# Two of four token chunks of the first layer projected inside the attention steps, and the second modulation inside the first maximum blocks

## The chip, the cores and the metric

One core of one Trainium2 chip runs the whole kernel. The metric is the device time of one execution in microseconds; the time before is the median of three executions. All times below come from these runs or from one profiled execution, whose own device time stands beside its span.

## What is computed

Two transformer layers over 2048 tokens of width 256, 16 heads of 16. Each layer first makes six vectors from a small conditioning vector (the modulation), then runs attention and a feed-forward part:

```python
mod = (_silu(c) @ wmod).reshape(1, 6, 1, -1)
sa, ca, ga, sb, cb, gb = ...                  # shifts, scales, gates
ga = (2 * (ga >= 0) - 1) * jnp.maximum(jnp.abs(ga), 0.25)
h = _layernorm(x) * (1 + ca) + sa
x = x + ga * attention(h)
h = _layernorm(x) * (1 + cb) + sb
x = x + gb * ffn(h)
```

The first layer's attention is causal, with a linear decay added to the scores, and its projections and scores are

```python
S = jnp.einsum('hid,hjd->hij', K, Q) * SCALE
S = jnp.where(delta < 0, -jnp.inf, S) + decay
C = jax.nn.softmax(S, axis=-1)
attn = jnp.einsum('hij,hjd->hid', C, V)
```

The second layer's attention is full, and its feed-forward part is a mixture of experts. The change touches the first layer's beginning alone.

## The kernel before

Tokens are worked in four **chunks** of 512. A hand-written list of items, the *walk*, gives one order for all engines: every engine goes through the whole walk and takes its own share of each item, in order, and semaphores tie the shares together. So an item put between two others stands in line between them on every engine that has a share of it.

Items of a chunk of layer 0 (line numbers are those of the profile):

- `st` and `nm`: layer-norm statistics (VectorE L1505, L1513), the reciprocal root on GpSimd (L827, L830), the normed rows (VectorE L1529).
- `ln`: eight transposes on TensorE (L1007), then two ScalarE copies into `hT` with shift and scale (L1317).
- `qk` side 0 (row side) and side 1 (key side): eight fp32 matmuls of 512 columns (L1019), a high fp16 part on ScalarE (L1334), a low part on VectorE (L1538), then two stores per side to DRAM (`parts`, SP queue, L706).
- `keys`: six loads of the split keys back from DRAM (L733), which wait for the stores to land. `rows`: the row-side operands of one unit (L715, L721).
- `v`: sixteen fp32 matmuls (L1040) and one bias addition on VectorE (L1546).
- `xb`: the output bias added to `x` on GpSimd (L843).

`mod` is one layer's modulation: 8 matmuls of 256 columns and 32 of one column (L984, L989), then three VectorE steps (L1477 to L1481). `mr` makes the second layer's shift rows (L997, L1486, L1487). `gates` is four VectorE instructions (L1491 to L1494).

Before the change the walk runs `prologue_walk` first: all four chunks, both modulations and both gate computations. Then `attention_walk(0)` runs.

Attention is cut into 16 **units** (four chunks of queries by four groups of four heads), and a unit into **steps**, one per 128 keys: 4 steps in units 0 to 3, 8 in units 4 to 7, 12 in 8 to 11, 16 in 12 to 15. A step has scores `sc` (TensorE L1095), exponentials (ScalarE L1347) and `pv` (TensorE L1120). The softmax needs a row maximum ahead of the scores: `max` blocks (TensorE L1064, two banks each, and VectorE reductions L1592), gathered by `mp` (L1600 to L1605), transposed by `mt` (L1077), copied by ScalarE (L1354) and written by four small DMAs, `place` (SP queue, L739). The first score of a unit waits for its `place`. The maximum blocks of later units are spread over the steps by a planner that keeps unit n's maxima six steps ahead. The first 14 blocks come before the first step.

In attention there are two PSUM slots of two banks each for `max`, `mt`, `ft`, `bt`, `op`, `ln`, and they are taken in turn. An item waits until the item two before it has been drained.

At the start of units 4, 8 and 12 a **bundle** stands in steps 2 to 6: `bt` and `op` (output projection, TensorE L1139 and L1149, VectorE L1573), `st`, `nm` and `ln` for the feed-forward input of the finished chunk. `during_attention` also hands out weight work in the steps: `load` items on the SP queue, and on GpSimd `wp`, `wd`, `wf` (splitting the second projections, the down weights and the feed-forward weights). `copy_out` (ScalarE L1362) runs once per unit, at the start of the next one, and serves as the unit clock below.

Of the kernel before, what the change touches and what calls it, by code (L numbers as in the profile page):

```python
# [136 lines left out]
def during_attention(y, n, k):  # L137

    if not y:
        if k == 1 and NG <= n < 2 * NG:  # L140
            return [("load", 0, n - NG)] + {0: [("wp",)], 1: [("wd", 0)], 3: [("wf", 0)]}.get(n - NG, [])
        s = first_step(0, n) + k - first_step(0, NG)
        return [("zero", s // 2)] if s >= 0 and s % 2 == 0 and s // 2 < NTILE else []
# [16 lines left out]

RT_PIECES = 6
# [3 lines left out]
def attention_walk(y, done):  # L165
# [3 lines left out]
    out = todo[0] + [("mp", y, 0)] + todo[1][:2] + [("mt", y, 0), ("place", y, 0)] + todo[1][2:6]  # L169
    given, ready = spread_blocks(y, todo[1][6:] + [b for part in todo[2:] for b in part])  # L170
# [213 lines left out]
def adaln_two_layers(nc, a):  # L384
    ctx = ExitStack()
    with ctx:
# [248 lines left out]
        def xh_buf(q, tc):  # L635
            return 1 if q % 2 else tc % 2
# [15 lines left out]
        def _(sp):  # L652
# [101 lines left out]
            load_x(2)  # L754
            load_x(3)
# [545 lines left out]
        def _(act):  # L1301
# [552 lines left out]
```

## Time and profile before

| | us |
|---|---|
| median of three runs (lowest, highest) | 1618.29 (1610.86, 1627.8) |
| the profiled execution, device time | 1617.96 |
| its span, first to last instruction | 1616.1 |
| TensorE busy, share of the span | 1435.5, 89% |
| VectorE busy | 1202.0, 74% |
| ScalarE busy | 1035.3, 64% |
| mean granted TensorE clock | 0.956 |

Busy times are of one engine over the span. A wait is named by what released it, and belongs to the instruction that stands behind it. The span starts with the prologue, 0 to 77.4 us; the maximum blocks ahead of the first step run from 77.4 to 93.9 us; the steps of the first attention then run to about 557 us.

### The profile page before, as it was taken

How to read it: one execution, taken by the hardware profiler on the slowest of the kernel's cores; microseconds unless marked ns; L12 is line 12 of the kernel's file. 1: busy time of each engine (PE TensorE's matmuls, PEld its weight loads, DVE VectorE, ACT ScalarE, POOL GpSimd, SP SyncE). 2: the span in 40 equal slices, each digit the busy share in tenths (PEclk: the TensorE clock that was granted, in tenths of full speed). 3: DMA queues.
4: the chain of work that ended last, by engine and by line, in shares of the span. 5: the costliest groups of instructions: out<-in, count | busy, mean ns of one | idle time of the engine just before them, and what ended most of it. 6: DMA issues, size and time to landing. Idle time of an engine off the chain costs nothing.

```text
span 1616.1 us, 35060 instructions
## 1 busy us (share of the span) xinstructions
PE 1435.5 (89%) x13272; PEld 604.2 (37%) x13272; DVE 1202.0 (74%) x1592; ACT 1035.3 (64%) x2043; POOL 306.7 (19%) x367
## 2 busy tenths in 40 slices
PE   7977888899899997985699998999899989998997
PEld 5633333333333353442133332333233333235674
DVE  4578788888786042787999988998899889716675
ACT  1235566777688832321389978998899879963442
POOL 1300231000000031224500704000400040036143
PEclk9979999999999998996699999999999999999999
DMA  6621121001000003224002000000000000012463
GB/s 217 121 56 40 48 64 36 26 29 46 5 2 2 1 13 67 46 46 116 20 6 52 7 6 7 7 6 6 6 7 6 6 2 2 5 56 79 140 180 107
DMA packets 57610, 68.53 MB, mean 42 GB/s; under 512 B 10563, under 2 KB 53123, under 8 KB 56707
## 3 DMA queue, kind: packets, MB, share of 16 engines
q1 hardware_dynamic: 54379, 57.90, 13.3%
q0 software_dynamic: 3072, 8.39, 1.7%
q8 instruction: 114, 1.87, 0.5%
q14 instruction: 45, 0.37, 0.1%
HBM read 45.29 MB, written 26.74 MB: 45 GB/s over the span
## 4 chain that ended last, share of the span: by engine, by line
PE 36%; DVE 15%; issue 7%; ACT 3%; POOL 2%; DMA 1%; SPq 0%; POOLq 0%; DVEq 0%; ACTq 0%
DVE mpart L1592 11%; PE psum L1120 11%; PE psum L1095 7%; PE psum L1064 5%; PE psum L1229 2%; PE psum L1184 2%; ACT probs L1347 2%; PE psum L1170 2%; PE psum L1161 2%; PE psum L1248 1%; PE psum L1028 1%; POOL sorted_x L905 1%; PE psum L1220 1%; POOL hT L923 1%; PE psum L1149 1%
## 5 line engine op out<-in xcount | busy, mean ns | idle before, releaser
L1592 DVE TENSOR_REDUCE mpart<-psum 128x2 f32<-128x1024 f32 (+2 forms) x832 | 915.7, 1156 | 121.6 <-PE psum L1064 95.7
L1347 ACT ACTIVATE probs<-psum 128x512 f32<-128x512 f32 (+3 forms) x1664 | 844.8, 573 | 184.3 <-PE psum L1095 104.0
L1120 PE MATMUL psum<-probs,v_region 128*17 128x256 f32 (+2 forms) x6144 | 497.9, 397 | 12.2 <-ACT out_sb L1362 8.2
L1064 PE MATMUL psum<-key_region,row_region 50*128 50x512 f16 (+3 forms) x1664 | 323.3, 384 | 85.5 <-DVE mpart L1592 66.1
L1095 PE MATMUL psum<-row_region,key_region 52*128 52x512 f16 (+3 forms) x1664 | 353.4, 380 | 20.0 <-ACT probs L1347 16.4
L1095 PEld LDWEIGHTS psum<-row_region,key_region 52*128 52x128 f16 x1664 | 98.2, 93 | 373.5 <-ACT probs L1347 302.1
L1120 PEld LDWEIGHTS psum<-probs,v_region 128*17 128x17 f32 x6144 | 102.9, 95 | 207.6 <-issue 109.4
L1064 PEld LDWEIGHTS psum<-key_region,row_region 50*128 50x128 f16 x1664 | 94.8, 94 | 182.9 <-DVE mpart L1592 120.2
L827 POOL TENSOR_SCALAR vare<-mv 128x4 f32<-128x4 f32 x16 | 3.7, 230 | 583.3 <-DVE mv L1513 580.6
L1382 ACT ACTIVATE probs<-psum,gate_s 128x512 f32<-128x512 f32 (+1 forms) x24 | 16.5, 687 | 76.0 <-PE psum L1161 76.0
L930 POOL TENSOR_TENSOR key_region<-probs,key_region 128x512 f16<-128x512 f32 (+1 forms) x24 | 27.9, 1164 | 184.8 <-ACT key_region L1391 184.7
L1616 DVE SCALAR_TENSOR_TENSOR probs<-psum,up_s,probs 128x512 f32<-128x512 f32 (+1 forms) x24 | 17.9, 746 | 54.5 <-PE psum L1170 45.3
L1161 PE MATMUL psum<-hT,ffn_w 128*128 128x512 f16 (+2 forms) x216 | 55.3, 394 | 2.0 <-issue 1.8
L1354 ACT ACTIVATE mrow_t<-psum 128x512 f16<-128x512 f32 x32 | 19.2, 599 | 57.4 <-PE psum L1077 57.1
L1170 PE MATMUL psum<-hT,ffn_w 128*128 128x512 f16 (+2 forms) x216 | 54.1, 387 | 0.0
L1229 PE MATMUL psum<-ffn_w,key_region 128*128 x276 | 50.0, 314 | 2.1 <-DVE key_region L1712 1.8
L1334 ACT ACTIVATE key_region<-psum,b_row 128x512 f16<-128x512 f32 x16 | 10.1, 683 | 56.7 <-DMA parts<-key_region 23.7
L1323 ACT ACTIVATE attn_region<-psum,modc 128x512 f32<-128x512 f32 x24 | 17.3, 773 | 45.4 <-PE psum L1007 45.4
L1398 ACT ACTIVATE key_region<-psum 128x176 f32<-128x176 f32 x46 | 14.6, 317 | 48.7 <-PE psum L1229 48.7
L905 POOL DMA_INDIRECT sorted_x<-row_region,idx x24 | 23.4, 977 | 110.3 <-issue 96.9
L916 POOL DMA_INDIRECT key_region<-sorted_y,idx x32 | 32.3, 1010 | 54.7 <-DMA sorted_y<-key_region 44.0
L923 POOL TENSOR_TENSOR hT<-attn_region,hT 128x512 f16<-128x512 f32 x24 | 27.7, 1173 | 73.9 <-ACT hT L1323 73.9
(175 smaller groups left out, 1359.8 us busy)
## 6 DMA issues: line engine op xcount, KB each, us to landing
parts<-key_region SPq DMA_DIRECT2D x32, 256.0 KB, 2.5
key_region<-parts SPq DMA_DIRECT2D x48, 128.0 KB, 4.4
row_region<-parts SPq DMA_DIRECT2D x192, 32.0 KB
sorted_x<-in_zero SPq DMA_DIRECT2D x46, 128.0 KB, 2.5
key_region<-sorted_x SPq DMA_DIRECT2D x46, 128.0 KB, 2.1
sorted_y<-key_region SPq DMA_DIRECT2D x46, 128.0 KB
key_region<-in_wmod SPq DMA_DIRECT2D x2, 1536.0 KB, 12.4
x_sb<-in_x SPq DMA_DIRECT2D x4, 512.0 KB, 7.8
```

The source lines that it names most:

```text
L905: nc.gpsimd.indirect_dma_start(sorted_x[b], bass.IndirectOffsetOnAxis(ap=idx[:, c * NT + t:c * NT + t + 1], axis=0), tok[t], None).then_in ...
L916: nc.gpsimd.indirect_dma_start(back[k % GB], None, sorted_y[b], bass.IndirectOffsetOnAxis(ap=idx[:, c * NT + t:c * NT + t + 1], axis=0)).t ...
L923: ins = nc.gpsimd.tensor_tensor(hT16[tc][:, 1, c, :], mod_t[xh_buf(q, tc)][:, c, :], hT16[tc][:, 0, c, :], ALU.subtract)
L1064: mm = pe.matmul(bank(b + par)[:, 0:w], rows[at, g, hp, r * P:(r + 1) * P], keys[at, g * HP + hp, q * CH:q * CH + w], start=True, stop=not ...
L1095: mm = pe.matmul(bank((e + par) % 3)[:, off:CH], keys[at, g * HP + hp, jt * P:(jt + 1) * P], rows[at, g, hp, off:CH], start=True, stop=not ...
L1120: mm = pe.matmul(psum[32 * h:32 * h + VW, SUM_BANK, lo:hi], v_sb[:, jt, g * HG + h, :], probs[:, (S0[y] + s) % 2, h, lo:hi], start=(jt == ...
L1161: mm = pe.matmul(psum[0:f, b, :], up_gate[y][0][:, u, d, FB[y] + c * P:FB[y] + c * P + f], hT16[tc][:, v, d, :], start=(m + d == 0), stop= ...
L1170: mm = pe.matmul(psum[0:f, b + 1, :], up_gate[y][1][:, u, d, FB[y] + c * P:FB[y] + c * P + f], hT16[tc][:, v, d, :], start=(m + d == 0), s ...
L1184: mm = pe.matmul(bank(b)[:, r * D:(r + 1) * D], hid[y][tc % 2][0:f, c, u, tok], down[y][c][0:f, v, :], start=(c + m == 0), stop=(c + m == ...
L1229: mm = pe.matmul(bank(b)[:, 0:2 * FE], xT[j % 2][:, u, k, :], expert_up_gate[:, :, v, k, bass.ds(which[j] * FE, FE)], start=(m + k == 0), ...
L1347: nc.scalar.activation(probs[:, (S0[y] + s) % 2, 2 * hp + par, off:CH], psum[:, e % 3, off:CH], ACT.Exp, scale=SCALES[y]).then_inc(s_p, 1)
L1592: V.tensor_reduce(mpart[:, n % NG, at:at + 2, q:q + 1], psum[:, b:b + 2, 0:w], AX.X, ALU.max).then_inc(drained(*item)[0], 1)
```

## The change

Chunks 2 and 3 leave the prologue. Their items are handed out after given steps of the first attention by a table. The second modulation, `mr` and the second gates go among the first eight maximum blocks. Scratch of the modulation (`csb`, `gtmp`) moves from the probabilities' buffer to a free part of `row_region`, so the first exponential no longer waits for the gates. Loads of `x` chunks 2 and 3 and of the second modulation's weights are issued after the constants. `load` items and `wp`, `wd`, `wf` come one unit later or more. Waits on buffers follow the new order.

```diff
 def during_attention(y, n, k):
     if not y:
-        if k == 1 and NG <= n < 2 * NG:
-            return [("load", 0, n - NG)] + {0: [("wp",)], 1: [("wd", 0)], 3: [("wf", 0)]}.get(n - NG, [])
+        late = LATE_CHUNKS.get((n, k), [])
+        if k == 1 and NG < n <= 2 * NG:
+            return [("load", 0, n - NG - 1)] + {2: [("wp",), ("wd", 0)], 3: [("wf", 0)]}.get(n - NG - 1, [])
         s = first_step(0, n) + k - first_step(0, NG)
-        return [("zero", s // 2)] if s >= 0 and s % 2 == 0 and s // 2 < NTILE else []
+        return late + ([("zero", s // 2)] if s >= 0 and s % 2 == 0 and s // 2 < NTILE else [])
...
+LATE_CHUNKS = {
+    (0, 1): [("st", 0, 2)], (0, 3): [("nm", 0, 2), ("xb", 0, 2)], (1, 2): [("ln", 0, 2)], (2, 0): [("qk", 0, 2, 0)],
+    (2, 2): [("qk", 0, 2, 1), ("keys", 0, 2)], (3, 0): [("v", 0, 2)],
+    (5, 2): [("st", 0, 3)], (5, 4): [("nm", 0, 3), ("xb", 0, 3)], (5, 6): [("ln", 0, 3)], (6, 2): [("qk", 0, 3, 0)],
+    (6, 4): [("qk", 0, 3, 1), ("keys", 0, 3)], (6, 6): [("v", 0, 3)],
+}
...
     out = todo[0] + [("mp", y, 0)] + todo[1][:2] + [("mt", y, 0), ("place", y, 0)] + todo[1][2:6]
+    if not y:
+        out[2:2], out[6:6], out[11:11] = [("mod", 1)], [("mr",)], [("gates", 1)]
...
 def prologue_walk():
-    out = [("cv",), ("st", 0, 0), ("nm", 0, 0), ("st", 0, 1), ("mod", 0), ("ln", 0, 0), ("nm", 0, 1), ("st", 0, 2)]
-    out += [("qk", 0, 0, 0), ("qk", 0, 0, 1), ("keys", 0, 0), ("ln", 0, 1), ("gates", 0), ("wo", 0), ("v", 0, 0), ("nm", 0, 2)]
-    out += [("st", 0, 3), ("rows", 0, 0), ("rows", 0, 1), ("rows", 0, 2), ("rows", 0, 3)]
-    out += [("qk", 0, 1, 0), ("qk", 0, 1, 1), ("keys", 0, 1), ("ln", 0, 2), ("v", 0, 1), ("nm", 0, 3)]
-    out += [("mod", 1), ("mr",), ("xb", 0, 0), ("xb", 0, 1), ("xb", 0, 2), ("xb", 0, 3)]
-    out += [("qk", 0, 2, 0), ("qk", 0, 2, 1), ("keys", 0, 2), ("ln", 0, 3), ("v", 0, 2), ("gates", 1)]
-    out += [("qk", 0, 3, 0), ("qk", 0, 3, 1), ("keys", 0, 3), ("v", 0, 3)]
-    return out
+    out = [("cv",), ("st", 0, 0), ("nm", 0, 0), ("st", 0, 1), ("mod", 0), ("ln", 0, 0), ("nm", 0, 1)]
+    out += [("qk", 0, 0, 0), ("qk", 0, 0, 1), ("keys", 0, 0), ("ln", 0, 1), ("gates", 0), ("wo", 0), ("v", 0, 0)]
+    out += [("rows", 0, 0), ("rows", 0, 1), ("rows", 0, 2), ("rows", 0, 3), ("xb", 0, 0), ("xb", 0, 1)]
+    return out + [("qk", 0, 1, 0), ("qk", 0, 1, 1), ("keys", 0, 1), ("v", 0, 1)]
...
+        spare = row_region[:, NG * HP * CH // 2:]
+        gtmp = spare[:, 0:4 * D].rearrange("p (k n) -> p k n", k=2)
+        csb = spare[:, NC[0] * D:NC[0] * D + 2 * KD * P].rearrange("p (k n) -> p k n", k=2 * KD)
...
                 elif it == ("load", 0, 1):
+                    sp.wait_ge(s_mod, NLAY)
                     load_down(0)
...
-                if s == 0 and y == 0 and hp == 0:
-                    act.wait_ge(s_mod, NLAY)
```

## Rows read from the trace of the kernel before

**Rows 1.** Busy by stage: stretch, length, PE, PEld, DVE, ACT, POOL, PEclk, DMA share, GB/s

```profile
43.72:77.40 33.68, 33.19 (x145) 23.24 (x143) 15.82 (x26) 9.00 (x14) 10.96 (x16) 1.00 0.51 117
77.40:93.90 16.50, 8.19 (x91) 3.71 (x90) 12.43 (x19) 0.60 (x1) 0.00 (x0) 0.66 0.86 150
112.70:153.00 40.30, 30.67 (x398) 13.46 (x396) 32.13 (x43) 20.84 (x53) 0.00 (x0) 0.96 0.08 21
187.60:254.10 66.50, 59.47 (x721) 22.63 (x719) 59.02 (x70) 46.64 (x103) 20.86 (x29) 0.97 0.22 68
254.10:299.80 45.70, 38.51 (x380) 15.36 (x377) 32.37 (x45) 27.76 (x57) 3.54 (x4) 0.89 0.09 23
```

**Rows 2.** Timeline of TensorE, 44 to 94 us: start, length, line, count, idle before

```profile
44.59 3.62 PE L1040 MATMUL psum<-w_v,hT 128*128 128x256 f32 x16
48.05 1.89 PE L984 MATMUL psum<-key_region,probs 128*128 128x256 f32 x8
...
55.07 3.60 PE L1019 MATMUL psum<-hT,w_row 128*128 128x512 f32 x8
...
77.41 0.23 PE L1064 MATMUL psum<-key_region,row_region 50*128 50x128 f16 x2
...
93.89 0.61 PE L1095 MATMUL psum<-row_region,key_region 52*128 52x512 f16 x2 [2.98 <-DMA row_region<-mrow_t]
```

**Rows 3.** Timeline of VectorE, 48 to 83 us

```profile
48.25 1.22 DVE L1546 TENSOR_TENSOR v_region<-psum,b_v 128x1024 f32<-128x1024 f32 x1 [2.20 <-PE psum L1040]
...
53.44 0.69 DVE L1477 COPY gab<-psum 128x512 f32<-128x512 f32 x1 [1.39 <-PE psum L989]
...
55.27 0.42 DVE L1486 TENSOR_SCALAR brow<-psum 128x256 f32<-128x256 f32 x1 [0.27 <-PE psum L997]
...
67.61 0.42 DVE L1491 TENSOR_SCALAR probs<-gab 128x512 f32<-128x512 f32 x1
...
69.25 0.69 DVE L1494 SCALAR_TENSOR_TENSOR gab<-probs 128x512 f32<-128x512 f32 x1
...
79.59 3.02 DVE L1592 TENSOR_REDUCE mpart<-psum 128x2 f32<-128x512 f32 x4 [0.16 <-PE psum L1070]
```

**Rows 4.** Timeline of the SP queue: keys of chunk 1, first three places

```profile
64.16 2.69 SPq L733 DMA_DIRECT2D key_region<-parts  x6
...
88.40 23.23 SPq L739 DMA_DIRECT2D row_region<-mrow_t  x12
```

**Rows 5.** Timeline of ScalarE, copy_out alone: ends of units 3, 4, 7, 8, 11

```profile
153.05 0.60 ACT L1362 ACTIVATE out_sb<-psum 128x512 f32<-128x512 f32 x1 [0.79 <-PE psum L1120]
...
187.56 0.60 ACT L1362 ACTIVATE out_sb<-psum 128x512 f32<-128x512 f32 x1
...
254.12 0.63 ACT L1362 ACTIVATE out_sb<-psum 128x512 f32<-128x512 f32 x1
...
299.80 0.63 ACT L1362 ACTIVATE out_sb<-psum 128x512 f32<-128x512 f32 x1
...
394.87 0.60 ACT L1362 ACTIVATE out_sb<-psum 128x512 f32<-128x512 f32 x1 [0.19 <-PE psum L1120]
```

**Rows 6.** Timeline of TensorE in unit 4: the bundle and the waits behind it

```profile
165.91 3.72 PE L1149 MATMUL psum<-w_o,attn_region 128*128 128x256 f32 x16
...
171.02 0.39 PE L1064 MATMUL psum<-key_region,row_region 50*128 50x512 f16 x2 [0.74 <-DVE x_sb L1573]
...
179.62 1.09 PE L1007 MATMUL psum<-ident,attn_region 128*128 128x128 f32 x8 [0.94 <-DVE mpart L1592]
...
183.84 0.23 PE L1095 MATMUL psum<-row_region,key_region 52*128 52x128 f16 x1 [2.52 <-ACT probs L1347]
```

**Rows 7.** Timeline of all engines: how one qk side is drained

```profile
32.72 1.26 ACT L1334 ACTIVATE key_region<-psum,b_col 128x512 f16<-128x512 f32 x2 [2.17 <-PE psum L1019]
...
33.44 1.41 DVE L1538 SCALAR_TENSOR_TENSOR key_region<-psum,b_col,key_region 128x512 f16<-128x512 f32 x2 [1.95 <-ACT key_region L1334]
```

**Rows 8.** Timeline of GpSimd in unit 8: the root of `st` behind `wf`

```profile
274.13 0.23 POOL L827 TENSOR_SCALAR vare<-mv 128x4 f32<-128x4 f32 x1 [25.03 <-DVE mv L1513]
```

More of the change, by code:

```diff
@@ L470, in adaln_two_layers @@
         w16 = [w[:, :, :].rearrange("p k n -> p (k n)").bitcast(F16).rearrange("p (h k n) -> p h k n", h=2, k=KD) for w in (w_row, w_col, w_v)]
-        prob_words = probs[:, :, :, :].rearrange("p b h t -> p (b h t)")
-        csb = prob_words[:, 0:2 * KD * P].rearrange("p (k n) -> p k n", k=2 * KD)
-        gtmp = prob_words[:, 2 * KD * P:2 * KD * P + 4 * D].rearrange("p (k n) -> p k n", k=2)
+        spare = row_region[:, NG * HP * CH // 2:]
+        gtmp = spare[:, 0:4 * D].rearrange("p (k n) -> p k n", k=2)
+        csb = spare[:, NC[0] * D:NC[0] * D + 2 * KD * P].rearrange("p (k n) -> p k n", k=2 * KD)
         sil = [probs[:, 0, b, :] for b in range(2)]
@@ L635, in xh_buf @@
         def xh_buf(q, tc):
-            return 1 if q % 2 else tc % 2
+            return 1 if q % 2 else min(tc, 1) if q == 0 else tc % 2
         def split_of(q, tc):
@@ L753, in _ @@
             load_attn()
-            load_x(2)
-            load_x(3)
             for par in range(2):
@@ L758, in _ @@
                 sp.dma_start(keys[64 * par + M0:64 * par + KS, :, :], a["col_max"]).then_inc(s_kc, 16)
-            load_wmod(1)
             for dst, name in ((identh, "identh"), (identb, "identb"), (gate_s, "gate_s"), (up_s, "up_s")):
@@ L763, in _ @@
                 sp.dma_start(dst[:, :, :], a[name]).then_inc(s_const, 16)
+            load_x(2)
+            load_wmod(1)
+            load_x(3)
             sp.dma_start(down_s[:, :], a["down_s"].partition_broadcast(P)).then_inc(s_const, 16)
@@ L1368, in copy_features @@
                     act.wait_ge(*split_of(2 * y + 1, i - 1))
+                    if y == 0 and i == 1:
+                        act.wait_ge(*filled("ln", 0, NCH - 1))
                 elif y:
@@ L1371, in copy_features @@
                 else:
-                    act.wait_ge(*filled("ln", 0, NCH - 1))
+                    act.wait_ge(*filled("ln", 0, NCH - 2))
                 nc.scalar.activation(attn_t[:, :, :].rearrange("p k t -> p (k t)"), both(bank_of(item)), ACT.Identity).then_inc(
@@ L1521, in normed @@
                     dve.wait_ge(*filled("op", q // 2, tc))
+                elif tc == NCH - 1 and q == 0:
+                    dve.wait_ge(*split_of(1, 0))
                 elif tc >= 2 and q == 0:
-                    dve.wait_ge(*filled("ln", 0, tc - 2))
+                    dve.wait_ge(*filled("ln", 0, tc - 1))
                 elif tc >= 2:
@@ L1558, in normalise @@
                 elif g == 0:
-                    dve.wait_ge(*filled("ln", 0, NCH - 2))
+                    dve.wait_ge(*filled("ln", 0, 0))
                 dve.wait_ge(*filled(*item))
```

## The prediction

> **What bounds the kernel now.** I read the busy times by stage first, then the timelines of TensorE, VectorE and the SP queue around the first score, then the unit clock. From 43.7 to 77.4 us TensorE is busy 33.2 of 33.7 us at full clock [rows 1]: the prologue's second half is a solid block of matmuls, and it ends when the first maximum block starts at 77.41 [rows 2]. Then the bound changes. From 77.4 to 93.9 TensorE is busy half the time, and VectorE 12.4 of 16.5 us [rows 1]: blocks go to and fro between the two engines through two slots, and the stage closes with a 2.98 us wait for the placed maxima before the first score at 93.89 [rows 2]. In units 1 to 3 TensorE is busy 30.7 of 40.3 us and VectorE 32.1; in units 5 to 7 it is 59.5 and 59.0 of 66.5 [rows 1]. The reader is to see that neither engine is saturated there, and that little is free: 9.6 us of TensorE in units 1 to 3, 7.0 us in units 5 to 7.
>
> The question is thus whether dense matmul work, taken from a stage where it costs its own length, is cheaper in a stage where two engines hand work to each other.
>
> **What the prologue loses.** After side 1 of chunk 1 is projected, at 43.72, the values of chunk 1 come directly, since the transposes of chunk 2 (43.72 to 44.59) are gone. They take 3.5 us (44.59 to 48.05 [rows 2]), and their addition on VectorE 1.2 us [rows 3], for which the first maximum block's slot now waits. So that block starts near 49.0, not 77.4: 28.4 us earlier. What was there is 7.0 us of second modulation and shift rows (48.05 to 55.07) and 23.2 us of chunks 2 and 3 (0.9 and then 55.07 to 77.41 [rows 2]), 11.6 us of TensorE per chunk.
>
> **What the maximum stage gains.** Its 16.5 us stay. The modulation's 7.0 us of TensorE stand in line between blocks. VectorE then has 1.6 us of shifts (53.44 to 55.0, where the idle before the next row begins), 0.8 us of shift rows (the row of 0.42 and its like) and 2.3 us of gates (67.61 to 69.94) [rows 3]. In the prologue these 4.7 us ran under matmuls; here the slots wait for them, and so does the maximum's transpose, since the gates stand before the two blocks that precede it. The sum is 11.7 us. Under the two TensorE parts one narrow reduction each can run; four take 3.0 us [rows 3], so I take off 1.1 us: 10.6 us. The first score comes at 49.0 + 16.5 + 10.6 = 76.1 us, which is **17.8 us earlier** than 93.9.
>
> The SP queue allows it. Its key loads of chunk 1 end at 66.85; the first place, 11.0 us after the first block before (88.40 [rows 4]), is due at 49.0 + 11.0 + 10.6 = 70.6.
>
> **What the steps gain.** Each late chunk puts six visits of work among the steps: 11.6 us on TensorE, about 7 us on VectorE, 4 on ScalarE, and on the SP queue four stores and six key loads (2.69 us of issue [rows 4], behind the stores' landing). The nearest thing in the trace is the bundle of unit 4: `bt`, `op`, `st`, `nm`, `ln`, with 3.72 us for `op` and 1.09 for each set of eight transposes, 5.9 us of TensorE [rows 6]. Unit 4 lasts 34.5 us (153.05 to 187.56), units 5 to 7 take 22.2 each [rows 5]. Unit 4 also has four more maximum blocks, 2.8 us by the reductions' size [rows 3]. So the bundle costs 34.5 - 22.2 - 2.8 = 9.5 us: its TensorE time and 3.6 us more. The same in unit 8 is 45.7 - 31.7 = 14.0 us [rows 5], at a mean clock of 0.89 [rows 1].
>
> The way it costs is in the rows. Behind `op` the next block waits 0.74 us for VectorE's addition; the transposes of `ln` wait 0.94 us for a slot, and the scores behind them 2.52 us for ScalarE, which first empties `ln` [rows 6]. Priced like the bundle, a late chunk is 11.6 + 3.6 = 15.2 us. Priced item by item it is more: `v` is an `op` (0.74); a `qk` side is drained by 0.6 us of ScalarE and 1.4 of VectorE [rows 7], 0.8 or 0.9 more than `op`, so 1.6 each; `ln` has two ScalarE copies where the bundle's has four, 0.94 + 1.3. That is 11.6 + 0.7 + 3.2 + 2.2 = 17.7, less the 0.6 us by which the bundle's own items (5.9 + 4.2) exceed its 9.5. I take the middle of 15.2 and 17.1, **16.2 us a chunk, 32.4 for both**. The floor is all free TensorE time used: 23.2 less 9.6 (units 1 to 3) and 4.7 (two thirds of 7.0) leaves 8.9 us. The ceiling is the price of unit 8 for both, 16.2 x 14.0 / 9.5 = 23.9 each, 47.7.
>
> The Trainium skill, in Perfetto Trace Analysis, Matmul Optimizations, says that the matmul engine scales its power with its use, so that matmuls should run back to back in batches; that speaks against cutting a dense block into pieces. The trace agrees in part: the solid stretch ran at 1.00, the maximum stage behind it at 0.66, between the levels of 1.2 and 2.4 GHz [rows 1]. By that rule alone the sum would be nearer its ceiling.
>
> **At no cost.** The loads of `x` and of the second modulation's weights are issued later, but nothing wants them before 49 us; without that cover each microsecond late is a microsecond of the first stage. The scratch's move and the first exponential's lost wait change no order. GpSimd's weight work moves by a unit: before, GpSimd idles 25.0 us between the end of `wf` and the root for the bundle of unit 8 [rows 8]; `wf` one unit later (22.2 us) leaves about 3. If that cover is gone, VectorE's `nm` waits, and all blocks behind it.
>
> **The sum.** -17.8 + 32.4 = +14.6 us. Against the profiled execution's own 1617.96 us (0.3 under the median of 1618.29) that is **1632.6 us**, 0.9% slower. Nothing later waits for a fixed moment, so the shift goes through to the end.
>
> **The rivals.**
>
> *The steps swallow the chunks.* VectorE is behind TensorE in units 1 to 3 (32.1 against 30.7 us busy [rows 1]), so TensorE could project while VectorE catches up. Then both chunks cost the floor, 8.9 us: -8.9, 1609.1 us. It turns the sign when both cost under 17.8, that is 8.9 each, below their 11.6 us of TensorE. Against it: behind `op` VectorE still had to be waited for [rows 6], so the bundle did not use free time. The Trainium skill, in Perfetto Trace Analysis, Optimization Strategy, says that a kernel whose most-contended engine changes over time may gain by interleaving its regimes; that is this rival, and its time is that floor. The bundles here do not bear it out.
>
> *The clock falls in the steps.* Items that leave TensorE idle behind them cost its clock, as in unit 8: 47.7 - 17.8 = +29.9, 1647.9 us. For it: 0.89 there, 0.66 in the maximum stage. Against: `qk` and `v` are themselves dense, and units 5 to 7 hold 0.97 [rows 1].
>
> *The early start is not had.* The change's aim fails if the SP queue, with stores, waits for their landing and key loads among its places, brings a place late. Three places took 23.2 us of the queue, waits included [rows 4]. If the first scores come only 8 us earlier, the sum is +24.4: 1642.4 us.
>
> **How the numbers follow.** My forecast has 0.55, swallowed chunks 0.22, the fallen clock 0.15, the late place 0.08. The forecast's own range is +8 to +22, 1626 to 1640. About 1% (16.2 us) is what a measurement of this kernel can tell from no change. Forecast beyond +16.2: some 0.3 of its 0.55, that is 0.17; with the two dear rivals 0.23 that makes 0.40 for slower. The floor is only 0.6% faster, and only with better clock in the first stage would it pass 1%: 0.08 for faster. The rest, 0.52, is within 1%. Both signs hold much chance, so the range for 8 in 10 goes from near the floor to short of the ceiling: 1610 to 1645.
>
> **What would show it.** Right: first maximum block at 48 to 50 us, first score at 75 to 78; the copy-out that ends unit 3 near 151.5 (153.05 - 17.8 + 16.2), that of unit 7 near 269, 15 later than before. The waits behind `qk` and `v` in units 2, 3 and 6 name VectorE's L1538 and L1546, and ScalarE's scores wait for TensorE through each `qk`. Wrong: units 1 to 3 grow by under 9 us (swallowed); granted clock below 0.9 in units 5 to 7; a score waiting several microseconds for `mrow_t`; VectorE's L1529 in unit 8 waiting for GpSimd's root.

## The result, and the profile after

The changed kernel takes 1633.37 us in the median of eleven runs (1627.52 to 1639.58); the kernel before, beside it, 1618.29 (1610.86 to 1627.8, eleven runs). The ratio is 1.0095, interval 1.0067 to 1.0122: 0.95% slower, 15.1 us, where 14.3 us (1632.6) were forecast. The profiled execution of after took 1637.87 us, its span is 1636.0 us, 19.9 more than that of before, so the pair of profiles shows 5 us more than the medians. The stage times in this section are of these two executions.

First the busy times by stage, with the columns of [rows 1]: the maximum stage, units 1 to 3, units 5 to 7, unit 8.

```profile
49.80:74.80 25.00, 17.00 (x136) 11.37 (x136) 14.56 (x27) 0.60 (x1) 0.00 (x0) 0.71 0.44 95
95.70:152.60 56.90, 44.79 (x438) 21.86 (x436) 35.83 (x48) 24.77 (x59) 0.00 (x0) 0.92 0.23 47
188.70:273.70 85.00, 73.98 (x761) 29.14 (x760) 65.79 (x87) 50.40 (x109) 20.65 (x31) 0.95 0.29 75
273.70:319.00 45.30, 38.35 (x380) 15.76 (x377) 32.43 (x45) 27.73 (x56) 12.96 (x14) 0.89 0.12 39
```

Units 1 to 3 last 56.9 us where they lasted 40.3 [rows 1], units 5 to 7 85.0 for 66.5. TensorE is busy 14.1 us longer in the first and 14.5 in the second, for 11.6 us of work priced per chunk, and idles 12.1 us (9.6 before) and 11.0 (7.0 before): each chunk brought its own length, slower matmuls and more idle time beside it. Unit 8 is as long as before.

The start of the kernel, by TensorE (the first maximum block, the modulation's parts, the maximum's transpose and the first score, as [rows 2]):

```profile
49.82 0.23 PE L1071 MATMUL psum<-key_region,row_region 50*128 50x128 f16 x2 [1.36 <-issue]
...
50.69 1.99 PE L991 MATMUL psum<-key_region,row_region 128*128 128x256 f32 x8 [0.24 <-DVE mpart L1601]
52.52 3.63 PE L996 MATMUL psum<-cs,key_region 128*128 128x1 f32 x32
...
59.39 3.78 PE L1004 MATMUL psum<-key_region,row_region 128*128 128x256 f32 x8 [0.63 <-DVE mpart L1601]
...
69.98 0.60 PE L1084 MATMUL psum<-identh,mp 128*128 128x128 f16 x4 [2.92 <-DVE mpart L1601]
...
74.81 0.61 PE L1102 MATMUL psum<-row_region,key_region 52*128 52x512 f16 x2 [0.72 <-DMA row_region<-mrow_t]
```

The first block starts 27.6 us earlier and the first score 19.1 us earlier. The transpose waits 2.92 us for a slot; VectorE's timeline shows the gates (67.26 to 69.59) in that time, ahead of the reduction that frees it. The wait for the placed maxima fell from 2.98 us [rows 2] to 0.72.

The unit clock, ScalarE's copy-outs that end units 3, 4, 6, 7 and 8, as [rows 5]:

```profile
152.63 0.60 ACT L1367 ACTIVATE out_sb<-psum 128x512 f32<-128x512 f32 x1 [0.85 <-PE psum L1127]
...
188.72 0.60 ACT L1367 ACTIVATE out_sb<-psum 128x512 f32<-128x512 f32 x1
...
252.14 0.60 ACT L1367 ACTIVATE out_sb<-psum 128x512 f32<-128x512 f32 x1
...
273.71 0.63 ACT L1367 ACTIVATE out_sb<-psum 128x512 f32<-128x512 f32 x1
...
319.02 0.63 ACT L1367 ACTIVATE out_sb<-psum 128x512 f32<-128x512 f32 x1
```

At the end of unit 3 the lead is gone (152.63 against 153.05 [rows 5]); at the end of unit 7 the kernel is 19.6 us behind, at the end of unit 8 19.2 and at the end of the span 19.9. Little happens to the difference later.

What a chunk does in the steps, by TensorE in units 2, 3 and 6:

```profile
116.27 0.23 PE L1071 MATMUL psum<-key_region,row_region 50*128 50x128 f16 x2 [1.63 <-DVE key_region L1547]
...
127.47 0.23 PE L1102 MATMUL psum<-row_region,key_region 52*128 52x128 f16 x1 [0.98 <-ACT probs L1352]
...
132.34 0.61 PE L1071 MATMUL psum<-key_region,row_region 50*128 50x512 f16 x2 [1.53 <-DVE mpart L1601]
...
133.43 6.27 PE L1047 MATMUL psum<-w_v,hT 128*128 128x256 f32 x16
...
141.02 0.39 PE L1071 MATMUL psum<-key_region,row_region 50*128 50x512 f16 x2 [0.71 <-DVE v_region L1555]
...
244.04 3.72 PE L1047 MATMUL psum<-w_v,hT 128*128 128x256 f32 x16
```

and by VectorE, the two low parts and the addition of chunk 2:

```profile
114.81 1.41 DVE L1547 SCALAR_TENSOR_TENSOR key_region<-psum,b_row,key_region 128x512 f16<-128x512 f32 x2 [3.38 <-ACT key_region L1341]
...
126.71 1.41 DVE L1547 SCALAR_TENSOR_TENSOR key_region<-psum,b_col,key_region 128x512 f16<-128x512 f32 x2 [3.65 <-ACT key_region L1341]
...
139.74 1.22 DVE L1555 TENSOR_TENSOR v_region<-psum,b_v 128x1024 f32<-128x1024 f32 x1 [5.53 <-PE psum L1047]
```

Each projection shows much the same picture. While TensorE projects, VectorE has nothing to reduce and stands still for 3.4 to 5.5 us; then TensorE waits for the drain, at the next block for VectorE (1.63 and 0.71 us) or at the next score for ScalarE (0.98 us). Neither engine uses the other's time.

### The profile page after: what moved, and what is told of

It is laid out like the page before. It is cut to its first block, busy times and chain, and to the rows that moved or that the text cites. A ratio compares the mean times of both kernels' runs of the same rounds, so it can differ in the third digit from the quotient of the medians.

```text
span 1636.0 us, 35060 instructions
## 1 busy us (share of the span) xinstructions
PE 1448.5 (89%) x13272; PEld 607.1 (37%) x13272; DVE 1199.5 (73%) x1592; ACT 1035.1 (63%) x2043; POOL 305.3 (19%) x367
## 4 chain that ended last, share of the span: by engine, by line
PE 36%; DVE 14%; issue 6%; ACT 3%; POOL 2%; DMA 1%; SPq 0%; POOLq 0%; DVEq 0%; ACTq 0%
DVE mpart L1601 11%; PE psum L1127 11%; PE psum L1102 7%; PE psum L1071 5%; PE psum L1191 2%; PE psum L1236 2%; ACT probs L1352 2%; PE psum L1177 2%; PE psum L1168 2%; PE psum L1255 1%; PE psum L1035 1%; POOL sorted_x L912 1%; PE psum L1227 1%; POOL hT L930 1%; PE psum L1156 1%
## 5 line engine op out<-in xcount | busy, mean ns | idle before, releaser
L1127 PE MATMUL psum<-probs,v_region 128*17 128x256 f32 (+2 forms) x6144 | 499.3, 398 | 12.1 <-ACT out_sb L1367 8.4
L1389 ACT ACTIVATE probs<-psum,gate_s 128x512 f32<-128x512 f32 (+1 forms) x24 | 16.5, 686 | 76.1 <-PE psum L1168 76.1
L1359 ACT ACTIVATE mrow_t<-psum 128x512 f16<-128x512 f32 x32 | 19.2, 600 | 70.7 <-PE psum L1084 70.1
L1330 ACT ACTIVATE attn_region<-psum,modc 128x512 f32<-128x512 f32 x24 | 17.3, 773 | 44.7 <-PE psum L1014 44.7
L912 POOL DMA_INDIRECT sorted_x<-row_region,idx x24 | 23.4, 977 | 110.5 <-DVE wsel L1709 103.8
L923 POOL DMA_INDIRECT key_region<-sorted_y,idx x32 | 31.1, 970 | 54.3 <-DMA sorted_y<-key_region 43.9
L1255 PE MATMUL psum<-key_region 88*128 x276 | 38.2, 274 | 2.2 <-DVE key_region L1733 2.2
## 6 DMA issues: line engine op xcount, KB each, us to landing
x_sb<-in_x SPq DMA_DIRECT2D x4, 512.0 KB, 10.3
```

The source lines that it names most:

```text
L912: nc.gpsimd.indirect_dma_start(sorted_x[b], bass.IndirectOffsetOnAxis(ap=idx[:, c * NT + t:c * NT + t + 1], axis=0), tok[t], None).then_in ...
L1127: mm = pe.matmul(psum[32 * h:32 * h + VW, SUM_BANK, lo:hi], v_sb[:, jt, g * HG + h, :], probs[:, (S0[y] + s) % 2, h, lo:hi], start=(jt == ...
L1255: mm = pe.matmul(bank(b)[:, 0:D], half_x[j % 2][0:HF, c, u, :], expert_down[0:HF, bass.ds(which[j], 1), c, v, :], start=(c + m == 0), stop ...
```

## The experiments

Each kernel was timed beside the kernel before, with 4 to 12 runs of its own (4 where the matmuls are doubled). Times of stages below are of the one profiled execution of each kernel, in us. The column "start" is where TensorE starts the values of chunk 0. Up to there every kernel gives TensorE the same work in the same order, so a difference in it is of the execution and not of the edit; it has to be taken off before two first blocks or first scores are compared.

| kernel | ratio to before, interval | start | first block | first score | units 0 to 3 | unit 4 | units 5, 6 | span |
|---|---|---|---|---|---|---|---|---|
| before | 1 | 33.4 | 77.4 | 93.9 | 59.2 | 34.5 | 45.6 | 1616.1 |
| after | 1.0095 (1.0067, 1.0122) | 34.5 | 49.8 | 74.8 | 77.8 | 36.1 | 63.4 | 1636.0 |
| modulation moved alone | 1.0078 (1.0050, 1.0105) | 31.1 | 77.2 | 102.2 | 60.4 | 39.3 | 44.4 | 1629.1 |
| chunks moved alone | 1.0054 (1.0024, 1.0085) | 33.2 | 57.5 | 71.5 | 76.4 | 36.0 | 62.5 | 1630.9 |
| chunk 3 late, chunk 2 not | 1.0110 (1.0079, 1.0142) | 34.1 | 69.9 | 94.9 | 62.0 | 36.3 | 63.2 | 1641.6 |
| late chunks in one piece | 1.0044 (1.0020, 1.0068) | 33.9 | 49.2 | 74.2 | 73.6 | 36.2 | 59.6 | 1628.6 |
| after, matmuls of chunks 2, 3 doubled | 1.0214 (1.0169, 1.0259) | 31.3 | 47.0 | 72.0 | 88.1 | 36.2 | 72.0 | 1650.0 |
| before, the same doubled | 1.0113 (1.0073, 1.0154) | 33.6 | 97.5 | 111.3 | 61.9 | 38.2 | 45.6 | 1640.1 |
| blocks in the prologue | 0.9975 (0.9956, 0.9993) | 30.1 | 51.9 | 90.8 | 59.5 | 39.0 | 44.5 | 1616.3 |
| modulation alone, rows late | 1.0022 (0.9996, 1.0048) | 34.2 | 71.9 | 98.5 | 60.3 | 36.2 | 46.5 | 1624.6 |
| blocks in the prologue, rows late | 0.9967 (0.9938, 0.9996) | 29.6 | 52.1 | 84.7 | 58.1 | 40.2 | 45.5 | 1612.9 |
| rows late alone | 1.0010 (0.9981, 1.0040) | 29.5 | 74.5 | 90.2 | 61.6 | 34.6 | 44.2 | 1608.1 |

**Do the steps hide any of a chunk's TensorE time?** Every sum of the projections of chunks 2 and 3 is made twice (the second pass restarts it), in the kernel after and in the kernel before: 10.4 us of TensorE more per chunk, 20.8 in all.

```diff
-                        for k in range(KD):
+                        for k in list(range(KD)) * (2 if tc >= 2 else 1):
```

> The changed kernel with every matmul of the late chunks' two sides and values made twice (the second pass starts the sum anew, so the result is the same): 20.8 us more TensorE work in the steps, nothing more on ScalarE, VectorE or the queues. Theory (a projection in the steps stops both engines, so its TensorE time counts in full): units 2, 3 and 6 grow by 20.8 us together, and the time by 19 to 22 us over the changed kernel. Rival (part of it runs in free time of TensorE): units 2, 3 and 6 grow by under 15 us.

> The kernel before with the same matmuls doubled, where they stand, in the prologue: the control for the doubled late chunks. Theory (TensorE is the bound of the prologue's second half): the first maximum block comes 20.8 us later than at 77.4, and the time is 20 to 22 us over the kernel before. Rival (the SP queue and its stores bound the prologue as much as TensorE): under 15 us.

Both theories held, the second within the spread of its four runs. In the steps the doubling costs 10.3 us in units 0 to 3 and 8.6 in units 5 and 6, 18.9 us of 20.8; between the ratios it is 0.0119, 19 us. The three units that hold the doubled matmuls (2, 3 and 6) grow by 20.7 us together; unit 5, where nothing was doubled, is 1.8 us shorter, at a granted clock of 0.92 instead of 0.87. In the prologue the doubling costs 0.0113, 18 us, or 21 us between the medians of these few runs. So a microsecond of projecting costs about as much in the steps as in the solid block: TensorE still idles in the steps, but the projections do not get that time. The copy-outs that end units 1, 2 and 3 of the doubled kernel after:

```profile
107.23 0.60 ACT L1367 ACTIVATE out_sb<-psum 128x512 f32<-128x512 f32 x1
...
137.53 0.60 ACT L1367 ACTIVATE out_sb<-psum 128x512 f32<-128x512 f32 x1 [2.43 <-PE psum L1127]
160.09 0.60 ACT L1367 ACTIVATE out_sb<-psum 128x512 f32<-128x512 f32 x1 [0.92 <-PE psum L1127]
```

Unit 2 lasts 30.3 us here and 23.4 in after: 6.9 of the 7.2 us of matmuls that two sides add there show.

**What do the pieces cost?** Both sides and the values of a late chunk stand in one step instead of three.

```diff
-    (0, 1): [("st", 0, 2)], (0, 3): [("nm", 0, 2), ("xb", 0, 2)], (1, 2): [("ln", 0, 2)], (2, 0): [("qk", 0, 2, 0)],
-    (2, 2): [("qk", 0, 2, 1), ("keys", 0, 2)], (3, 0): [("v", 0, 2)],
-    (5, 2): [("st", 0, 3)], (5, 4): [("nm", 0, 3), ("xb", 0, 3)], (5, 6): [("ln", 0, 3)], (6, 2): [("qk", 0, 3, 0)],
-    (6, 4): [("qk", 0, 3, 1), ("keys", 0, 3)], (6, 6): [("v", 0, 3)],
+    (0, 1): [("st", 0, 2)], (0, 3): [("nm", 0, 2), ("xb", 0, 2)], (1, 2): [("ln", 0, 2)], (2, 0): [("qk", 0, 2, 0), ("qk", 0, 2, 1), ("keys", 0, 2), ("v", 0, 2)],
+    (5, 2): [("st", 0, 3)], (5, 4): [("nm", 0, 3), ("xb", 0, 3)], (5, 6): [("ln", 0, 3)], (6, 2): [("qk", 0, 3, 0), ("qk", 0, 3, 1), ("keys", 0, 3), ("v", 0, 3)],
```

> The changed kernel with both sides and the values of a late chunk put one behind the other after one step (2, 0) and (6, 2), in place of three steps each. Theory (behind each visit TensorE idles while ScalarE and VectorE drain it): the drains of the first two of three run under the next one's matmuls, so 2 x 1.5 us less per chunk, about 6 us below the changed kernel. Rival (only the TensorE time counts, since VectorE stands still through each projection): within 2 us of the changed kernel. Rival (the clock): a solid 11 us of matmuls keeps the clock up, and units 3 to 5 lose their stretches at 0.86 to 0.88, another 3 to 6 us less.

The three projections follow each other, and one tail is left behind them:

```profile
109.66 3.70 PE L1024 MATMUL psum<-hT,w_row 128*128 128x512 f32 x8 [0.28 <-DVE mpart L1599]
113.20 3.60 PE L1024 MATMUL psum<-hT,w_col 128*128 128x512 f32 x8
116.63 3.62 PE L1045 MATMUL psum<-w_v,hT 128*128 128x256 f32 x16
...
121.57 0.23 PE L1069 MATMUL psum<-key_region,row_region 50*128 50x128 f16 x2 [0.72 <-DVE v_region L1553]
```

Units 0 to 3 are 4.2 us shorter than in after, units 5 and 6 are 3.8 us shorter, and the median is 6.5 us lower, 1626.84, near the 6 us of the theory. The sum of the table's differences to before is now 14.4 and 14.0 us a chunk, where after has 18.6 and 17.8. Busy and idle time of TensorE part the gain (units 0 to 3, then 5 and 6, of before, of after and of this kernel, with the columns of [rows 1]):

```profile
93.89:153.05 59.16, 47.22 (x608) 21.69 (x610) 45.74 (x65) 30.13 (x76) 0.00 (x0) 0.89 0.06 15
187.56:233.11 45.55, 40.48 (x490) 15.39 (x486) 40.15 (x49) 31.37 (x70) 11.45 (x19) 0.95 0.21 66
```

```profile
74.81:152.63 77.82, 61.98 (x648) 30.08 (x650) 52.84 (x83) 33.98 (x82) 4.03 (x6) 0.87 0.17 36
188.72:252.14 63.42, 54.92 (x530) 21.89 (x526) 46.29 (x66) 35.06 (x75) 8.09 (x11) 0.94 0.28 72
```

```profile
74.20:147.78 73.58, 59.99 (x648) 28.51 (x650) 52.88 (x83) 34.11 (x82) 4.04 (x6) 0.89 0.16 38
183.96:243.54 59.58, 52.57 (x530) 21.90 (x526) 46.57 (x66) 35.25 (x75) 17.09 (x25) 0.96 0.32 82
```

Against after, TensorE idles 2.3 and 1.5 us less, 3.8 us for the four drains that are gone, and is busy 2.0 and 2.3 us less on the same number of matmuls. In the first stretch `v` of chunk 2 alone, 6.27 us in after and 3.62 here, is more than that; in the second about half (1.1 us) lies in unit 5, which the edit does not touch. So about half the gain is the waits behind the pieces, and half faster matmuls, of which a part may be of the execution. The intervals of the two ratios, both against before, overlap in a sliver (1.0067 to 1.0068).

**What did the modulation contribute?** First it was put back into the prologue of after, so that the chunks alone are moved:

```diff
-    if not y:
-        out[2:2], out[6:6], out[11:11] = [("mod", 1)], [("mr",)], [("gates", 1)]
...
-    out += [("rows", 0, 0), ("rows", 0, 1), ("rows", 0, 2), ("rows", 0, 3), ("xb", 0, 0), ("xb", 0, 1)]
-    return out + [("qk", 0, 1, 0), ("qk", 0, 1, 1), ("keys", 0, 1), ("v", 0, 1)]
+    out += [("rows", 0, 0), ("rows", 0, 1), ("rows", 0, 2), ("rows", 0, 3), ("xb", 0, 0), ("xb", 0, 1), ("mod", 1), ("mr",)]
+    return out + [("qk", 0, 1, 0), ("gates", 1), ("qk", 0, 1, 1), ("keys", 0, 1), ("v", 0, 1)]
```

> The changed kernel with the second modulation and the shift rows back in the prologue, ahead of chunk 1's projections, and the gates between them; chunks 2 and 3 stay in the steps. Theory (the chunks are the loss): within 4 us of the changed kernel, first score 1 to 4 us earlier than its 74.8 us, units 0 to 3 and 5 to 6 as in the changed kernel. Rival (the modulation costs): 10 us or more below the changed kernel, near the kernel before.

The theory held: the median is 3.9 us below after, and units 0 to 3, 5 and 6 are within 1.4 us of those of after. The maximum stage without the modulation lasts 14.0 us; with it 25.0. So the modulation costs 11.0 us in the stage and saves 7.7 in the prologue (first block 57.5 against 49.8): 3.3 us lost, of which 1.3 are the later start of after. The ratios agree in direction, 1.0054 against 1.0095, with overlapping intervals.

Then it was moved alone, in the kernel before:

```diff
+    if not y:
+        out[2:2], out[6:6], out[11:11] = [("mod", 1)], [("mr",)], [("gates", 1)]
...
-    out += [("mod", 1), ("mr",), ("xb", 0, 0), ("xb", 0, 1), ("xb", 0, 2), ("xb", 0, 3)]
-    out += [("qk", 0, 2, 0), ("qk", 0, 2, 1), ("keys", 0, 2), ("ln", 0, 3), ("v", 0, 2), ("gates", 1)]
+    out += [("xb", 0, 0), ("xb", 0, 1), ("xb", 0, 2), ("xb", 0, 3)]
+    out += [("qk", 0, 2, 0), ("qk", 0, 2, 1), ("keys", 0, 2), ("ln", 0, 3), ("v", 0, 2)]
```

> The kernel before with only the second half of the change: the second modulation, its shift rows and its gates among the first eight maximum blocks; all four chunks stay in the prologue. Theory (the chunks are the loss): the prologue loses 7.0 us of TensorE and the maximum stage grows by 8.5 to 10.6 us, so the first score comes 1.5 to 3.6 us later than in the kernel before (93.9 us), and the time is +1 to +4 us. Rival (the modulation in the maximum stage is what costs): +10 us or more.

This was a miss: the time, 11.8 us more between the medians, is the rival's. The stage grew as it should, 25.0 us for 16.5, but the prologue got no shorter: the first block starts at 77.2, though 7 us of matmuls had gone, and counted from the start column it is even 2.1 us later than in before. TensorE, ScalarE and the SP queue of that kernel show why:

```profile
63.44 5.54 PE L1021 MATMUL psum<-hT,w_row 128*128 128x512 f32 x8 [6.35 <-ACT hT L1319]
```

```profile
59.07 1.26 ACT L1336 ACTIVATE key_region<-psum,b_row 128x512 f16<-128x512 f32 x2 [14.86 <-DMA parts<-key_region]
```

```profile
38.61 0.80 SPq L717 DMA_DIRECT2D row_region<-in_row_const  x1
...
54.28 1.31 SPq L723 DMA_DIRECT2D row_region<-parts  x3
55.63 2.29 SPq L708 DMA_DIRECT2D parts<-key_region  x4
```

The SP queue issues the row loads of units 0 to 3 for 17.0 us (38.61 to 55.59) and only then chunk 1's four stores. Until these have landed, ScalarE's next piece into `key_region` waits, 14.86 us by its row. Its next piece of `hT` is late, and TensorE waits 6.35 us. In the kernel before, ScalarE waits about as long, but the modulation's matmuls stand in that time, and TensorE waits 0.49 us:

```profile
62.48 1.26 ACT L1334 ACTIVATE key_region<-psum,b_row 128x512 f16<-128x512 f32 x2 [15.96 <-DMA parts<-key_region]
```

The test moves the row loads of units 1 to 3 behind the key loads that follow:

```diff
-    out += [("st", 0, 3), ("rows", 0, 0), ("rows", 0, 1), ("rows", 0, 2), ("rows", 0, 3)]
-    out += [("qk", 0, 1, 0), ("qk", 0, 1, 1), ("keys", 0, 1), ("ln", 0, 2), ("v", 0, 1), ("nm", 0, 3)]
+    out += [("st", 0, 3), ("rows", 0, 0)]
+    out += [("qk", 0, 1, 0), ("qk", 0, 1, 1), ("keys", 0, 1), ("rows", 0, 1), ("ln", 0, 2), ("v", 0, 1), ("nm", 0, 3)]
...
-    out += [("qk", 0, 2, 0), ("qk", 0, 2, 1), ("keys", 0, 2), ("ln", 0, 3), ("v", 0, 2)]
+    out += [("qk", 0, 2, 0), ("qk", 0, 2, 1), ("keys", 0, 2), ("rows", 0, 2), ("rows", 0, 3), ("ln", 0, 3), ("v", 0, 2)]
```

> The kernel with the modulation alone moved, and the row loads of units 1 to 3 (13 us of the SP queue) taken from ahead of chunk 1's stores: unit 1's behind chunk 1's key loads, units 2 and 3 behind chunk 2's. Theory (with the modulation alone moved, the prologue did not shorten because the SP queue reached chunk 1's stores 15 us late, ScalarE waited for a stage buffer, and TensorE waited 6.3 us for ScalarE): the first maximum block at about 70 us, not 77.2, and 5 to 7 us below the kernel with the modulation alone moved. Rival (the transfers themselves are the bound, not their issue): first block at 75 us or later.

TensorE's wait is gone, the first block starts at 71.9 (8.4 us earlier, counted from the start column) and the median falls by 7.2 us: it is the order of issue. What is left of moving the modulation, with SP out of the way, is a ratio of 1.0022, 3.6 us, and a first score 3.9 us later than in before, counted from the start column. That is near what the theory of the first test had (1.5 to 3.6 us, +1 to +4). The same reordering in the kernel before, with nothing else moved:

> The kernel before with that reordering of SP's row loads alone, nothing else moved. Theory (in the kernel before TensorE's own projections and modulation cover SP's 18 us, with little to spare, so SP's order alone brings next to nothing): first maximum block at 76 to 78 us, as before, and the time within 3 us of the kernel before. Rival (SP held the kernel before as well): the first maximum block 3 us or more earlier than 77.4 and the time 3 to 7 us less.

The theory held: the time stays (ratio 1.0010). The first block of its profile is 2.9 us earlier, at the border between the two expectations, but its start is 3.9 us earlier, ahead of everything that was reordered. Counted from there the first block comes 1.0 us later and the first score 0.2 us later than in before, so SP's order held nothing back in that kernel.

**One chunk late instead of two.** Chunk 2 goes back to the prologue, behind chunk 1.

```diff
-    (0, 1): [("st", 0, 2)], (0, 3): [("nm", 0, 2), ("xb", 0, 2)], (1, 2): [("ln", 0, 2)], (2, 0): [("qk", 0, 2, 0)],
-    (2, 2): [("qk", 0, 2, 1), ("keys", 0, 2)], (3, 0): [("v", 0, 2)],
...
-    return out + [("qk", 0, 1, 0), ("qk", 0, 1, 1), ("keys", 0, 1), ("v", 0, 1)]
+    return out + [("qk", 0, 1, 0), ("qk", 0, 1, 1), ("keys", 0, 1), ("st", 0, 2), ("nm", 0, 2), ("ln", 0, 2), ("v", 0, 1), ("xb", 0, 2),
+                  ("qk", 0, 2, 0), ("qk", 0, 2, 1), ("keys", 0, 2), ("v", 0, 2)]
```

> The changed kernel with chunk 2 back in the prologue; chunk 3 alone is projected in the steps of units 5 and 6. Theory (each chunk in the steps costs its 11.6 us of TensorE and about 6.5 us of waits behind it): units 0 to 3 shrink by about 18.5 us, the first score comes 11.6 us later, so the time is about 7 us below the changed kernel and 8 us above the kernel before. Rival (the loss is one of the places, the clock falling in units 3 to 5 behind chunk 2): near the kernel before, 13 us or more below the changed one.

A miss: the ratio is above that of after, where 7 us less was forecast, and the first score comes 20.1 us later for 11.6. That is partly the edit's own doing: statistics, GpSimd's root and the normed rows of chunk 2 now stand on TensorE's path, and TensorE waits for them:

```profile
51.49 1.94 PE L1013 MATMUL psum<-ident,attn_region 128*128 128x128 f32 x8 [6.96 <-DVE attn_region L1537]
```

Units 0 to 3 shrank by 15.8 us and not 18.5: they have the matmuls of before again, but TensorE is busy 50.6 us with them for 47.2, at a granted clock of 0.82 for 0.89. What the kernel does show is that the late chunk 3 alone lengthens units 5 and 6 by 17.6 us, as it does in after (17.8), so chunk 3 costs the same whether chunk 2 is late or not, and the rival falls.

**Is there a better exchange?** The maximum stage uses TensorE half the time, the prologue VectorE half the time [rows 1]. So fourteen maximum blocks, with `mp`, `mt` and `place` of unit 0, were put among the projections of chunks 2 and 3 in the kernel before.

```diff
+    b, c = pairs_of(0, 0), pairs_of(0, 1)
+    out += b[0:2] + [("qk", 0, 2, 0)] + b[2:5] + [("qk", 0, 2, 1), ("keys", 0, 2)] + b[5:8] + [("ln", 0, 3), ("mp", 0, 0)]
+    out += [("v", 0, 2), ("mt", 0, 0), ("place", 0, 0), ("gates", 1)]
+    out += c[0:2] + [("qk", 0, 3, 0)] + c[2:4] + [("qk", 0, 3, 1), ("keys", 0, 3)] + c[4:6] + [("v", 0, 3)]
```

> The kernel before with the opposite move: all four chunks stay in the prologue, and the first 14 maximum blocks with their transpose and place are put among the projections of chunks 2 and 3. Theory (dense TensorE work and VectorE's reductions overlap there, since VectorE is half idle in the prologue and four slots are free): TensorE gains about 5 us of blocks in the prologue, and the 16.5 us stage between the last values and the first score goes, so the first score comes at about 83 us, not 93.9, and the time is 9 to 11 us below the kernel before. Rival (the SP queue with stores and key loads holds the first place back): first score at 90 us or later, within 4 us of the kernel before.

```profile
62.45 6.68 PE L1022 MATMUL psum<-hT,w_col 128*128 128x512 f32 x8 [5.52 <-DVE key_region L1541]
```

```profile
60.27 1.26 ACT L1337 ACTIVATE key_region<-psum,b_row 128x512 f16<-128x512 f32 x2 [17.06 <-DMA parts<-key_region]
```

The first score came at 90.8, as the rival had it: 3.1 us earlier than in before, with a start that is 3.3 us earlier, so none of it is the move's. The time is 0.25% lower; no row here shows where that comes from. The rows do show the same wait of ScalarE for chunk 1's stores (17.06 us), with TensorE 5.52 us late and then slow on the next side (6.68 us where 3.6 is usual). With the row loads reordered as above:

> The kernel with fourteen maximum blocks in the prologue, and SP's row loads of units 1 to 3 issued behind the key loads of chunks 1 and 2 instead of ahead of chunk 1's stores. Theory (what held the blocks back was SP's order of issue, which kept ScalarE's buffers of chunk 1's sides waiting): TensorE's wait of 5.52 us in the prologue goes, the first score lies at 83 to 85 us where it was 90.8, and the time is 6 to 10 us under that kernel's 1616.95, about 1609, a ratio to the kernel before near 0.993. Rival (the blocks are bound by their own banks or by the projections' VectorE work, SP or not): within 3 us of 1616.95, with the first score at 89 or later.

```profile
59.38 3.70 PE L1022 MATMUL psum<-hT,w_col 128*128 128x512 f32 x8 [1.34 <-DVE key_region L1541]
```

The cause held and the price did not. TensorE's wait is 1.34 us for 5.52, the side takes 3.70 us, and the first score comes at 84.7. Of the 9.2 us by which it leads before, 3.8 are the earlier start and 5.4 the move's. The time fits the smaller number: 1613.5 us against 1620.87, ratio 0.9967, 5 to 7 us or 0.33%, with an interval that ends just under 1; it is 3.5 us under the kernel without the reordering, where 6 to 10 were forecast. These two are the only versions here that lie below the kernel before, and they can't be told apart from each other, since their intervals overlap. Unit 4 takes back 5.7 us in this profile, first this kernel, then the kernel before:

```profile
142.80:183.00 40.20, 32.42 (x289) 14.77 (x287) 26.12 (x38) 19.41 (x39) 8.71 (x10) 0.75 0.14 37
```

```profile
153.05:187.56 34.51, 26.74 (x289) 12.70 (x286) 24.71 (x38) 19.36 (x40) 8.72 (x10) 0.96 0.15 44
```

The same 289 groups of matmuls are busy 5.7 us longer at a granted clock of 0.75 instead of 0.96. Three other kernels have a long unit 4 too (38.2 to 39.3 us), with the work unchanged. What makes the clock fall there in one kernel and not in another stays open.

## Why the prediction was right, and which of its terms were not

**The early start.** Forecast 17.8 us, measured 19.1, or 20.2 counted from the start column, since this execution of after started 1.1 us later than that of before. The first block at 49.0 came at 49.82 (the 49.0 is 0.6 more than its own terms, 43.7 + 3.5 + 1.2, add up to). The price of the modulation in the stage, 10.6 us, measured 11.0. The term that was off is the base: the 16.5 us do not stay. Without the modulation the stage is 14.0 us, since the wait for the placed maxima, 2.98 us in [rows 2], is 0.72. In before and in the kernel with late rows alone (2.45 us), SP issues the place right behind six key loads; in after, and in seven of the experiments, three microseconds or more lie between the two, and the wait is 0.7. No run moves the key loads alone, so that the late landing is theirs is argued from these ten kernels. The step "its 16.5 us stay" took over a wait that went with the change.

**The steps.** Forecast 16.2 us a chunk, measured 18.6 (units 0 to 3) and 17.8 (units 5 and 6), 4.0 us over for both. The forecast is 11.6 for the chunk's matmuls and 4.6 for waits, the middle of a bundle-like 3.6 and an item-by-item 5.5. TensorE's busy and idle times, shown with the one-piece kernel above, split what was measured: 12.2 for the chunk's own matmuls (1.09, 3.70, 3.70 and 3.72), 3.9 and 3.4 more idle time than before, and 2.5 and 2.2 for matmuls that ran slower. In units 0 to 3 the last term is `v` (6.27 us against 3.72). In units 5 and 6 it is a balance: unit 5, with the matmuls of before and eight transposes, is busy 24.4 us for 20.3, at a granted clock of 0.87 for 0.98, while unit 6 ran at 1.00 for 0.92.

So the step that failed is that the sum gave the clock nothing, and kept it for a rival; the waits it had rather too dear. That the item-by-item price of 17.7 (17.1 after its correction) lay near the measured one is luck: what it had too much in waits, the slower matmuls made up. The one-piece kernel, 14.4 and 14.0 us a chunk, lies under even the bundle-like price of 15.2.

One reading under the bundle was wrong as well. Unit 4 has four more maximum blocks than units 5 to 7 in the walk, but its 34.5 us are counted between copy-outs, and five of those blocks stand ahead of the copy-out that starts the count. In the trace of before VectorE makes 20 reductions of blocks between these two copy-outs, busy 19.5 us, and 55 in the three units after, busy 55.0. That is 1.2 us more than the mean of the three, not 2.8, so the bundle cost some 11.1 us and not 9.5: as a model for a chunk's waits it would have been dearer, and further off.

VectorE's 3.2 us for a chunk's statistics and normed rows (1.40, 0.38 and 1.37) stood in no term of the sum. In unit 5 of after TensorE waits 1.60 us for the reduction right behind the statistics.

**The sum.** -19.1 + 18.6 + 17.8 gives +17.3, and units 4 and 7 add 1.6 and 0.6: 19.5 of the 19.9 us between the profiles. The two errors, +4.0 and -1.3, make 2.7 us. That the medians came within 0.8 us of the forecast is closer than the terms were, and that much is luck: the profiled execution of after was 4.5 us above its own median. What the prediction had right is the sign and its reason: the lead is real, and two chunks in the steps cost about twice as much as it.

**The rivals.** *The steps swallow the chunks* is excluded by the price itself, 18.6 and 17.8 us for 11.6, and by the doubled matmuls, 20.7 of 20.8 us in the units that hold them. The Trainium skill, in Perfetto Trace Analysis, Optimization Strategy, says that performance may be improved by interleaving regimes with different most-contended engines. Here it was, by a third of a per cent, the other way round, with blocks brought to the projections (ratio 0.9967), and not with projections brought to the steps (1.0095). *The clock falls* came in part: some 4.7 us of slower matmuls in the two stretches, where the rival had 15.3 above the forecast. Units 1 to 3 ran at 0.92 for 0.96, unit 4 at 0.88 for 0.96, and units 5 to 7 at 0.95 for 0.97, not below 0.9. *The early start is not had* did not come: the place waited for no earlier DMA, its issue began at 71.25 beside the 70.6 forecast, behind key loads that ended at 66.44:

```profile
63.75 2.69 SPq L739 DMA_DIRECT2D key_region<-parts  x6
71.25 22.29 SPq L745 DMA_DIRECT2D row_region<-mrow_t  x12
```

**Pieces.** The Trainium skill, in Perfetto Trace Analysis, Matmul Optimizations, says that it is important that matmuls execute back to back in batches, since the matmul engine scales its power with its use. The one-piece kernel bears out the batches, 6.5 us for the same work; about half of that is TensorE's idle time and not the clock, as told above.

**The signs named ahead.** The first block fell in its range, the first score (74.81) just ahead of 75 to 78; the copy-out of unit 3 came at 152.63 for 151.5, that of unit 7 at 273.71 for 269, late by what the chunks cost more. The waits behind `qk` and `v` name VectorE's two lines. GpSimd's root in unit 8 was left a margin of 3.43 us, for 3 forecast:

```profile
293.73 0.23 POOL L834 TENSOR_SCALAR vare<-mv 128x4 f32<-128x4 f32 x1 [3.43 <-DVE mv L1520]
```

**What the prediction did not see** is the SP queue under the prologue. It took the 7.0 us of modulation for a plain saving. With the chunks gone that held (7.7 us); moved alone, it shortened the prologue by nothing until the row loads were issued later.

## What to carry to other kernels

Here dense work cost its full length where two engines hand work to each other, plus one drain for each piece it was cut into, plus what its stretches lost in granted clock. So price the drains item by item, give the clock a term of its own, and keep the pieces together. Before a cut is booked as a saving, look for what lies just under the bound, here an in-order DMA queue whose early loads held back stores that a buffer waited for. Before two profiles are compared, look for a point up to which both kernels do the same, and count from there. To overlap the two stages, it was the many small items with a slow partner engine that could be brought to the dense work, for a third of a per cent, and not the dense work to them.

## What the hardware showed that was not expected

- The same work does not start equally fast in each execution. The values of chunk 0 start between 29.5 and 34.5 us in the twelve profiles, with the same matmuls ahead of them. The 32 matmuls of one column in the first modulation took 6.8 us in seven of them and 3.7 to 4.0 in five; before, then the kernel with late rows alone:

```profile
12.95 6.83 PE L989 MATMUL psum<-cs,key_region 128*128 128x1 f32 x32
```

```profile
12.93 3.71 PE L989 MATMUL psum<-cs,key_region 128*128 128x1 f32 x32
```

  The granted clock is 1.00 in the slow one and 0.99 in the fast one, so it does not tell them apart; the cause is open.
- The time of one kernel goes with the mean granted clock of the execution. Twelve runs of the kernel with late rows alone go from 1610.08 us at a mean clock of 0.957 to 1628.56 at 0.945. Its profile, 8.0 us shorter in span than that of before, is one of the fast ends, and its median shows no gain. Differences of a few microseconds between two profiles are to be read stage by stage, with the clock beside them.
- The same sixteen matmuls took 3.72 us and 6.27 us within one execution. The granted clock was 0.59 in the long stretch, between its two levels of 1.2 and 2.4 GHz, and 1.00 in the short one, which is the upper level (all three rows from after):

```profile
133.43:139.70 6.27, 6.27 (x22) 4.85 (x20) 0.79 (x1) 0.60 (x1) 0.00 (x0) 0.59 0.95 113
244.04:247.76 3.72, 3.72 (x23) 3.03 (x21) 0.47 (x1) 0.00 (x0) 0.00 (x0) 1.00 0.24 64
127.50:133.40 5.90, 3.79 (x49) 1.53 (x49) 5.35 (x9) 2.70 (x7) 0.00 (x0) 0.86 0.47 137
```

  In the 5.9 us before the long stretch (last row) TensorE was busy 3.8 us, and it had just waited 1.53 us for a reduction. In the long stretch the DMA engines were busy too (0.95, against 0.24), but that is not what tells: the doubled values of chunk 3 ran at 1.00 with the DMA engines at 0.93, and in the kernel with chunk 3 alone late the values of chunk 1 took 5.02 us at 0.72 with the DMA engines at 0.16, right behind the transposes that TensorE had waited 6.96 us for.
- SP needed 17.0 us to issue the row loads of four units in the kernel with the modulation alone moved, 32 DMAs, 0.53 us each. The stores behind them in the queue had to wait for that.
